# One-hots compared directly, the score split in wide parts, and the edge columns turned after the last product of the first stage

## The edit

The kernel after has no `hot16`, no transposes of it and no copies of them. VectorE compares `rel_cols` with a row of numbers in PSUM and writes the one-hot in f32 into the buffer `hot`; for the transposed one-hot, the relative destinations of a block are stored once in memory in bf16 (`rel_flat`), loaded broadcast over 64 partitions, and compared with the partition's number. In the first stage the split of the destination score moves from GpSimd, batch by batch, to VectorE in three wide parts, each with one store; the scatters start as soon as the packing is done; the lists are loaded back after batch 32 instead of 42. The window bases are subtracted from the rows before they are turned. The transposes of the edge columns come after the last product, as before.

```diff
-    SPLIT = 9
-    SCATTER_AT, RELOAD_AT = 34, 42
+    RELOAD_AT, STORE_REL_AT = 32, FULL_TILES // T0 + 1
+    PARTS0 = [(0, 28), (28, 44), (44, FULL_TILES // T0 + 2)]
+    STORE_PARTS_AT = [34, 47]
...
             for bt in FIRST:
                 store_row0(bt)
...
+                if bt.b == STORE_REL_AT:
+                    sp.wait_ge(rows_f, 3)
+                    sp.dma_start(rel_flat.rearrange("(k p e) -> p k e", p=P, e=P), rel16.rearrange("p (k e) -> p k e", k=ROWT)).then_inc(w_saved, 16)
+                if bt.b in STORE_PARTS_AT:
+                    store_part(STORE_PARTS_AT.index(bt.b))
+            store_part(len(PARTS0) - 1)
...
-                at_least(sp, R[0]["hot_ready"], blk.b - 1)
+                at_least(sp, hotT_ready, blk.b - 1)
+                sp.sem_inc(waited, 1)
+                sp.dma_start(rel_row[s][:, 0:n * P], rel_flat[bass.ds(blk.chunk * P, n * P)].partition_broadcast(WINDOW)).then_inc(rel_in[s], 16)
+                at_least(sp, R[0]["self_hot"], blk.b - 1)
...
             pool.wait_ge(consts_ok, N_CONSTS)
-            for bt in FIRST:
-                split_row0(bt)
-                if bt.b == SCATTER_AT:
-                    scatter_runs(0)
-                if bt.b == SCATTER_AT + 2:
-                    scatter_runs(1)
+            scatter_runs(0)
+            scatter_runs(1)
...
                 for q in range(BLOCK_GROUPS):
-                    if nxt and q < len(nxt.sizes):
-                        copy_turned(nxt, q)
                     if blk and 0 < q < len(blk.sizes):
                         copy_group(0, blk, q - 1)
                 if nxt:
-                    copy_hot(nxt)
+                    prepare(nxt)
...
+            def turn_cols(k):
+                at_least(pe, cols_done, 4 * (k - 1))
+                for j, rows in enumerate((dst_f, src_f, w_rows, fv_rows)):
+                    pe.transpose(banks[6 + k % 2][:, j * P:(j + 1) * P], rows[:, k * P:(k + 1) * P], ident[:, :]).then_inc(cols_turned, 1)
...
-            pe.wait_ge(p0_row, len(FIRST))
             pe.wait_ge(consts_ok, N_CONSTS)
-            pe.wait_ge(base_ok, 1)
-            pe.matmul(banks[4][:, 0:ROWT * P // GROUP], ones[0:1, :], base_f[0:1, :], start=True, stop=True).then_inc(base_mm, 1)
+            pe.wait_ge(base_done, 3)
+            for k in range(ROWT):
+                mm = pe.matmul(banks[7][:, k:k + 1], base_wide[0:1, k * P:(k + 1) * P], ones[0:1, 0:1], start=True, stop=True)
+            mm.then_inc(base_mm, 1)
             pe.wait_ge(rows_f, 2)
             for k in range(ROWT):
-                at_least(pe, cols_done, 4 * (k - 3))
-                for j, rows in enumerate((dst_f, src_f, w_rows, fv_rows)):
-                    pe.transpose(banks[k % 4][:, j * P:(j + 1) * P], rows[:, k * P:(k + 1) * P], ident[:, :]).then_inc(cols_turned, 1)
+                turn_cols(k)
...
                 ahead = len(nxt.sizes) if nxt else 0
-                for q in range(min(2, ahead)):
-                    turn_hot(nxt, q)
                 if blk:
                     pe.wait_ge(R[0]["hot_ready"], blk.b + 1)
+                    pe.wait_ge(R[0]["self_hot"], blk.b + 1)
                     pe.wait_ge(prob_ready, blk.b * 3 + 2)
                 sum_scaled(0)
                 if ahead:
                     pick(nxt, 0)
-                if ahead > 2:
-                    turn_hot(nxt, 2)
...
+            def split_part(part):
+
+                lo, hi = tiles_of(part)
+                both, full = adst_all[:, lo:hi, 0:H], adst_all[:, lo:hi, H:2 * H]
+                piece = [rec16[:, lo:hi, j * H:(j + 1) * H] for j in range(PARTS)]
+                left, total, own = left_all[:, lo:hi, :], both_all[:, lo:hi, :], rec_all[:, lo:hi, AW // 2:AX // 2]
+                at = part * SPLIT
+                dve.wait_ge(p0_row, PARTS0[part][1])
+                dve.tensor_copy(piece[0], full).then_inc(p0_split, 1)
...
-            def hot16_rows(blk):
-
-                n, rows = sum(blk.sizes), blk.rows
-                at_least(dve, hotT_turned, blk.group)
-                at_least(dve, R[0]["hot_ready"], blk.b)
+            def hot_rows(blk):
+
+                n, s = sum(blk.sizes), blk.slot
+                at_least(dve, R[0]["group_done"], (blk.b - 1) * BLOCK_GROUPS)
                 dve.sem_inc(waited, 1)
-                one_hot(0, blk, hot16, hot16_ready)
+                one_hot(0, blk, hot[s], R[0]["hot_ready"])
+                dve.wait_ge(rel_in[s], 16 * (blk.turn + 1))
+                dve.sem_inc(waited, 1)
+                dve.tensor_scalar(hotT[s][:, 0:n * P], rel_row[s][:, 0:n * P], row_no[HALF:P, 0:1], None, ALU.is_equal).then_inc(hotT_ready, 1)
...
                 if nxt:
-                    hot16_rows(nxt)
+                    hot_rows(nxt)
                 if blk:
 
                     dve.wait_ge(prob_ready, blk.b * 3 + 1)
```

More of the change, by code:

```diff
@@ L168, in build, with first_stored, tiles_of @@
         FIRST.append(Batch(b, b % 2, b // 2, t * P, 1, P if t < FULL_TILES else LAST_NODES))
-    def first_stored(sems, eng):
+    def first_stored(sems, parts, eng):
         for s in range(ROWS0):
-            eng.wait_ge(sems[s], 32 * len(range(s, len(FIRST), ROWS0)))
+            eng.wait_ge(sems[s], 16 * len(range(s, len(FIRST), ROWS0)))
+        eng.wait_ge(parts, 16 * (len(PARTS0) + 1))
+    def tiles_of(part):
+        lo, hi = PARTS0[part]
+        return FIRST[lo].n0 // P, FIRST[hi - 1].n0 // P + FIRST[hi - 1].tiles
     FINISH = [Batch(b, b % ROWS1, b // ROWS1, b * T1 * P, T1, P) for b in range(FULL_TILES // T1)]
@@ L207, in build @@
         flat_w, flat_fv = dram("flat_w", (FLAT, 1)), dram("flat_fv", (FLAT, 1))
+        rel_flat = dram("rel_flat", (CPAD * P,), BF16)
         sums = sb("sums", [P, KB * N])
@@ L258, in build @@
         REC = 32
+        SELVES = 2800
         sums3 = sums[:, :].rearrange("p (k n) -> p k n", k=KB)
@@ L267, in build @@
         prob_p = [banks[4 + s][:, 288:288 + BLOCK * H] for s in (0, 1)]
-        self_prob_p = [banks[s][HALF:P, 0:BLOCK_GROUPS * H] for s in (0, 1)]
-        def turned16(half):
-            return banks[half][0:WINDOW, 0:GROUP * P // 2].bitcast(BF16)
+        self_prob_p = [banks[0][HALF:P, s * 32:s * 32 + BLOCK_GROUPS * H] for s in (0, 1)]
         def gathered(slot, width):
@@ L299, in build @@
         base_f = take(ROWT * P // GROUP)
-        base_all = take(ROWT * P // GROUP)
         self_from, self_to = take(GROUPS), take(GROUPS)
-        self_all = take((FULL_TILES + 1) * H).rearrange("p (t h) -> p t h", h=H)
+        base_wide = take(ROWT * P)
         take = carve(work)
@@ L307, in build @@
         x_t = [take(T0 * D).rearrange("p (t k n) -> p t k n", t=T0, k=KB) for s in (0, 1)]
[L308 to L312, removed]
+        row0 = [take(T0 * TW).rearrange("p (t f) -> p t f", t=T0) for s in range(ROWS0)]
+        NT = FULL_TILES + 1
+        take = carve(heads)
+        adst_all = take(NT * 2 * H).rearrange("p (t a) -> p t a", t=NT)
+        rec_all = take(NT * AX // 2).rearrange("p (t a) -> p t a", t=NT)
+        rec16 = rec_all.rearrange("p t a -> p (t a)").bitcast(BF16).rearrange("p (t a) -> p t a", t=NT)
+        left_all, both_all = (take(NT * H).rearrange("p (t h) -> p t h", t=NT) for _ in range(2))
+        rel16 = take(ROWT * P // 2).bitcast(BF16)
+        STAGED = NT * (4 * H + AX // 2) + ROWT * P // 2
+        take = carve(heads[HALF:P, STAGED:N - SELVES])
+        hotT = [take(BLOCK * P // 2).bitcast(BF16) for s in (0, 1)]
+        rel_row = [take(BLOCK * P // 2).bitcast(BF16) for s in (0, 1)]
+        adst_rec = [take(BLOCK_GROUPS * AX // 2) for s in (0, 1)]
+        adst = [rec.bitcast(BF16) for rec in adst_rec]
         plain_src, plain_dst = idx[0][:, 0:1], idx[1][:, 0:1]
@@ L336, in build @@
         x1_in = [take(D).rearrange("p (t f) -> p t f", t=1) for s in (0, 1)]
-        assert take(0).shape[1] == 0
-        take = carve(heads[HALF:P, N - 4096:N])
+        take(SELVES)
+        take = carve(heads[HALF:P, N - SELVES:N])
         selves = [take(BLOCK_GROUPS * GW) for s in (0, 1)]
@@ L342, in build @@
         self_mask, self_w = take(GROUPS), take(GROUPS)
-        assert x1_in[1].shape[1] == 1 and 3 * D * KB + CPAD < N - 4096
         def self_rows(slot, width):
@@ L385, in build @@
             R[r]["rows"] = [sem(f"r{r}_rows{s}") for s in (0, 1)]
-            R[r]["self_hot"] = sem(f"r{r}_self_hot") if r else None
+            R[r]["self_hot"] = sem(f"r{r}_self_hot")
         self_rows_in = [sem(f"self_rows_in{s}") for s in (0, 1)]
         adst_in = [sem(f"adst_in{s}") for s in (0, 1)]
-        hot16_ready, hotT_turned, hotT_copied, adst_done = sem("hot16_ready"), sem("hotT_turned"), sem("hotT_copied"), sem("adst_done")
+        hotT_ready, adst_done = sem("hotT_ready"), sem("adst_done")
+        rel_in = [sem(f"rel_in{s}") for s in (0, 1)]
+        parts_out = sem("parts_out")
         adst_group = sem("adst_group")
@@ L431, in build @@
         N_ROW_DMAS = 4 * 3 + 2
-        N_CONSTS = 14
```

(118 more changed lines are left out.)

49 lines of the change are left out of this document (19 added, 30 removed).

## The computation

```python
h = jnp.einsum('ni,hio->hno', x, W)                       # 8 heads of 32
attn_src = jnp.einsum('hno,ho->hn', h, a_src[..., 0])
attn_dst = jnp.einsum('hno,ho->hn', h, a_dst[..., 0])
edge_attn = leaky_relu(attn_src[:, src] + attn_dst[:, dst], 0.2)
edge_attn_exp = jnp.exp(edge_attn - jnp.max(edge_attn))
attn_sum = segment_sum(edge_attn_exp.T, dst, num_segments=N)
attn_norm = edge_attn_exp / (attn_sum[dst].T + 1e-10)
out = segment_sum((attn_norm[..., None] * h[:, src]).transpose(1, 0, 2), dst, num_segments=N)
x = layernorm(x + out.reshape(N, 256) + x)
# then two rounds of  segment_sum(w[:, None] * h[src], dst) + b,  a last product, and a layernorm
```

## Baseline

| | before |
|---|---|
| time, median of 3 runs | 6412.65 us (6412.09 to 6417.97) |
| the profiled execution's own time | 6408.08 us |
| its span | 6406.2 us |
| granted TensorE clock, mean | 0.831 |
| TensorE matmul busy | 4922.5 us (77%) |
| VectorE busy | 2885.4 us (45%) |
| ScalarE busy | 1821.9 us (28%) |
| GpSimd busy | 4663.3 us (73%) |
| DMA moved | 806.56 MB, mean 126 GB/s |

### Profiler output for the unedited kernel

The page is one execution under the profiler, slowest core; times in us unless marked ns, Lnnn a source line. Parts: engine busy times, 40 slices in busy tenths (PEclk is TensorE's granted clock), DMA queues, the critical chain, the costliest instruction groups (busy, mean ns, idle before and its releaser), DMA issues. The chain is left out here.

```text
span 6406.2 us, 108567 instructions
## 1 busy us (share of the span) xinstructions
PE 4922.5 (77%) x21118; PEld 2608.4 (41%) x21118; DVE 2885.4 (45%) x8280; ACT 1821.9 (28%) x5579; POOL 4663.3 (73%) x5198
## 2 busy tenths in 40 slices
PE   4588888888888885888888888886777777777776
PEld 3444444444444463444444444443333333333333
DVE  5355565655556574333333333333444444444444
ACT  2244444444444452111111111111222222222222
POOL 7477777777777756777777777776777777777775
PEclk8788888888888867888888888888888888888888
DMA  4544444444444454444444444443444444444443
GB/s 111 155 119 120 120 119 120 120 121 120 119 120 119 120 170 142 124 125 124 124 125 125 124 125 124 124 125 104 130 131 130 132 131 130 132 130 131 132 130 107
DMA packets 491384, 806.56 MB, mean 126 GB/s; under 512 B 169641, under 2 KB 339998, under 8 KB 491326
## 3 DMA queue, kind: packets, MB, share of 16 engines
q0 software_dynamic: 225712, 624.70, 34.5%
q1 hardware_dynamic: 221195, 142.27, 8.0%
q10 hardware_dynamic: 44418, 38.94, 1.9%
HBM read 747.76 MB, written 57.71 MB: 126 GB/s over the span
## 5 line engine op out<-in xcount | busy, mean ns | idle before, releaser
L694 POOL DMA_INDIRECT work<-table,idx x4689 | 4442.2, 947 | 1534.9 <-issue 1288.5
L1064 PE MATMUL wide<-work,hots 128*64 128x256 f32 (+1 forms) x9378 | 2900.1, 463 | 777.4 <-DMA work<-table,idx 584.4
L1064 PEld LDWEIGHTS wide<-work,hots 128*64 128x64 f32 x9378 | 1423.4, 163 | 1908.5 <-issue 1366.8
L1647 DVE TENSOR_TENSOR sums<-sums,wide 128x128 f32 x782 | 225.8, 289 | 2053.6 <-PE wide L1080 1912.2
L787 ACT ACTIVATE group_sums<-wide 64x256 f32<-64x256 f32 (+1 forms) x1173 | 444.6, 379 | 1929.7 <-PE wide L1069 1916.5
L1069 PE MATMUL wide<-heads 64*64 64x256 f32 (+1 forms) x2346 | 859.8, 451 | 0.0
L1634 DVE TENSOR_SCALAR hots<-wide,rel_cols,heads 128x64 f32<-128x64 f32 x3126 | 810.7, 334 | 93.9 <-DVE sums L1647 89.5
L1080 PE MATMUL wide<-ident,group_sums 64*128 64x64 f32 x2346 | 384.3, 244 | 126.7 <-ACT group_sums L787 106.3
L1069 PEld LDWEIGHTS wide<-heads 64*64 64x64 f32 x2346 | 243.4, 145 | 573.0 <-issue 573.0
L1469 DVE TENSOR_TENSOR work<-work,wide 128x1024 f32<-128x1024 f32 x391 | 464.7, 1216 | 4.9 <-ACT wide L826 0.7
L1080 PEld LDWEIGHTS wide<-ident,group_sums 64*128 64x128 f32 x2346 | 232.4, 138 | 438.7 <-issue 413.8
(11 more groups left out here) (195 smaller groups left out, 3501.4 us busy)
## 6 DMA issues: line engine op xcount, KB each, us to landing
heads<-table SPq DMA_DIRECT2D x1173, 64.0 KB
work<-table,idx POOLq DMA_INDIRECT x4689
table<-work SPq DMA_DIRECT2D x48, 264.0 KB, 2.7
table<-heads ACTq DMA_DIRECT2D x129, 96.0 KB
heads<-table SPq DMA_DIRECT2D x129, 96.0 KB, 2.5
out<-heads ACTq DMA_DIRECT2D x129, 96.0 KB
work<-in_x SPq DMA_DIRECT2D x48, 256.0 KB, 3.7
work<-in_x SPq DMA_DIRECT2D x20, 512.0 KB, 4.2
```

The source lines that it names most:

```text
L694: pool.indirect_dma_start(gathered(blk.slot, widths[r])[0:blk.rows, c, 0:row_widths[r]], None, tables[r], bass.IndirectOffsetOnAxis(ap=idx ...
L1064: mm = pe.matmul(banks[2 + half][0:WINDOW, 0:widths[r]], hot[blk.slot][0:rows, c * WINDOW:(c + 1) * WINDOW], gathered(blk.slot, widths[r]) ...
L1647: dve.tensor_tensor(win, win, new, ALU.add).then_inc(R[r]["added"], 1)
```

## Expected

GpSimd's gathers were taken to set the attention round's pace, closely followed by a VectorE-TensorE ring, which the new wait lengthens. 6412.65 + 395 (attention blocks) - 15 (first stage) gave about 6790 us, between 6560 and 7050.

## Timing with the edit

The kernel now needs 2.2% more time.

The kernel after takes 6550.28 us (median, 6548.62 to 6552.14); the kernel before takes 6412.37 us beside it. The ratio is 1.0215, with a 95% interval of 1.0197 to 1.0233: 138 us slower. The loss is clear of the noise, and close to 2%. The profiled execution took 6552.14 us, with a span of 6550.3 us and a mean granted clock of 0.818.

A forecast was written before the change was run, and what follows sets the result against it.

The forecast's parts named there:

- The order becomes group sum, one-hot, transposed one-hot, scaling, next group sum, 3.3 us in which TensorE has nothing to add: Attention round: one-hots wait for the third group sum ahead of the scaling, so TensorE has nothing to add for 3.3 us.
- A block of some 17.5 us, or 19.8 us with the clock lowered again; between the two, 18.4: Attention round: block rises from 15.35 us to an expected 18.4, 3.0 us for each of 131 blocks, +395 us.
- The other members: TensorE's block after the gap: 2.6 us first sum, 1.2 picks and turn, 2.6 second sum, 0.8 to next maximum.
- If the new idle time lowers the clock again: Attention round: eight products take 3.79 us after idling, 1.96 when busy; with a lowered clock a block reaches 19.8 us.
- The first stage gains an estimated 15 us: First stage: it loses GpSimd's split and scatters earlier, an estimated 15 us gained.
- The early scatters: First stage: scatters starting earlier, named with the loss of GpSimd's split for an estimated 15 us gain.
- Rounds two and three stay: Second and third rounds: no change in time expected.
- The strongest way to the other side: Attention round: clock stays up, third sum comes sooner, wait covered; block 14.8 us, kernel 6330 us; chance of faster 0.12.

## Looking back

### Why the direction was right and the size was wrong

The main cause of the 138 us is a wait: VectorE may write the next block's one-hot into the shared buffer only when the third group sum is done, and the wait stands ahead of its scaling, so TensorE idles 3.24 us, and a second of the block's three group sums runs at the lower clock. That made the block of the attention round 17.04 us in place of 15.35, 221 us in 131 blocks, against 77 us gained in the first stage. These are the 144 us between the two profiled executions. With the one-hots moved behind the first scaling, the kernel fell from 6550.3 to 6365.1 us; with the separate bf16 buffer and ScalarE's copy put back, to 6338.2 us. That wait alone, added to the kernel before, took it from 6412 to 6609.6 us.

- "The order becomes group sum, one-hot, transposed one-hot, scaling, next group sum, 3.3 us in which TensorE has nothing to add": right. The trace has that order, and 3.23 us from the end of one sum to the start of the next. The transposed one-hot, put at 0.9 us, took 0.62.
- "A block of some 17.5 us, or 19.8 us with the clock lowered again; between the two, 18.4", 3.0 us more in each of 131 blocks, 395 us: the first term that was mis-sized. The clock did fall, the eight products after the gap took 3.61 us and not 1.96, and still the block took 17.04 us. The other members were too long: from the first sum to the second 1.2 us were put, where 0.75 passed; from the second sum to the next maximum 0.8, where 0.25 passed; from that maximum's transpose to the third sum 1.9 us passed, where the kernel before has 2.3 (1213.40 to 1215.68); from the start of the third sum to the start of the one behind the gap 7.5 passed, where 8.2 were put. That is 2.1 us less, against the 1.65 that the slow products cost. With the transposes the ScalarE copies between them had gone as well, and VectorE did its other work while TensorE was busy; that this made the members short is likely and was not tried. So the term was 1.69 us a block and not 3.0: 174 us too much.
- "If the new idle time lowers the clock again": the prediction left open whether the idle time or the clock costs. The loss needs both. With twelve idle transposes added in the gap, and VectorE's wait still there, the kernel took 6334.7 us and the block 15.35 us: at the full clock the wait hides behind the gathers. With the wait added alone to the kernel before, blocks whose sums were all fast took 14.5 us, and each slow sum added about 1.5. The kernel after has two slow sums in every block where the kernel before has one, so the second, by these numbers an estimate, carries nearly all of the 1.69 us. But without the wait the slow sums do little harm: with it removed the granted clock only rose from 0.80 to 0.83, and the loss was gone. The Trainium skill, page "TensorE: Matmul & The Clock Gate", section "Loop structure matters more than you think", says that the loop nest decides whether the products stay warm, and that they run cold where a long wait stands between them. This trace agrees (granted clock 0.94 with the gap filled, 0.80 without), with a wait for VectorE where the page's example waits for a DMA.
- "The first stage gains an estimated 15 us": the second mis-sized term. It gained 77 us. The split was counted as a small thing, but each batch's store, and the load behind it, waited for GpSimd, whose operations of 0.2 us took up to 2.1 us while VectorE packed. Only 40 of them were done in 60 us, and TensorE worked 16.64 us of these 60 and waited 43.4 us for the loads; without GpSimd's operations it worked 58.50. Nine such operations a batch put back in otherwise the new first stage, with the edge lists at their old batches, moved the first gather from 199.0 to 300.8 us, 13 us later than in the kernel before, which was not followed. The early scatters, which the prediction named, and the early reload did not make the gain: with the reload at its old place the first gather started at 199.0 us and not 210.6, and in all four kernels that were read the first gather followed 26 to 31 us behind the last product, with the scatters long done. The Trainium skill, page "GPSIMD Engine Reference", section "Key points", says that GpSimd shares its SBUF interfaces with VectorE and is in contention with instructions that have two SBUF inputs; the predicated copies here have two, and the 2.1 us agree.
- "Rounds two and three stay": right. From the first gather of the second round to the last of the third, both kernels take 3,941 us.
- The two errors went the same way and added up: 174 us too much loss in the attention round and 62 us too little gain in the first stage are 236 of the 240 us between the 6790 forecast and the 6550 measured. Either one alone would have left a time inside the range of 6560 to 7050, near 6616 or 6728 us; together they led 10 us below it. The direction came out right by the right mechanism, the wait. It also needed the first stage's gain to stay below that loss, and the prediction had this gain at a fifth of its size.
- The strongest way to the other side, that VectorE's wait would be covered by a clock that stays up, with 14.8 us a block and 6330 us, did not happen in the kernel after. The added idle transposes brought it about. That their 6334.7 us are so close to 6330 is luck: the block took 15.35 us and not 14.8, and the first stage's 77 us made up for it.

The broadcast load and the second comparison are no cause of the loss. Both were still there in the kernels of 6338 and 6335 us, where the block took 15.40 and 15.35 us.

### What to carry to other kernels

Before a copy through a small buffer is saved, look at who still reads the target, and at what stands behind the new wait in the same engine's order: placed behind the first scaling the wait cost 27 us here against a separate buffer, and 212 us where it stood. Where TensorE gets an idle gap, read the duration of the same products on both sides of it, and count the slow ones in each block; the mean clock can hide them. Filler work in the gap tells in one run whether the wait still costs anything at the full clock, and it can raise the clock above what it was before the change. Small GpSimd operations in a chain that loads depend on must be read in the stretch where VectorE is busiest, not in a quiet one.

### What the runs showed of the hardware

In the kernel before, one GpSimd operation with two inputs of 128 x 16 numbers takes 0.21 us beside a quiet VectorE and 2.11 us beside predicated copies of 2.13 us each: in that stretch one small operation finishes per long VectorE instruction.

The granted clock does not follow from one gap alone. After a filled gap with 1.70 us still idle the products took 2.01 us; after 3.24 us idle, 3.61 us. In the kernel before with the wait added, idle times of 1.56 and 0.41 us ahead of the same products left them at 2.00 us in one block, 1.45 and 0.53 us at 3.45 us in the next, and 1.55 and 0.41 us at 3.52 us in the one after.

What a group sum at the lower clock costs depends on what else sets the block. In the kernel before, blocks take 15.04 us with no slow sum and 15.39 with one. With the wait added they take 14.5, 16.0, 17.7 and 19.1 us with none to three.

Adding twelve transposes a block, 1.53 us of TensorE work, made the kernel after 216 us faster.
